# Attention prologue and query path: q of two heads from one product, three places for q, the query weights held once

## The chip, the cores and the metric

The kernel runs on one core of one Trainium2 chip. The metric is the device time of one execution in microseconds (us); the figure compared is the median of three runs, 3264.82 us for the kernel before.

## What is computed

Four graph layers over 4096 nodes with 256 features, each followed by a residual and a layer norm. The change touches only the first, a masked attention with four heads of 64 features:

```python
qkv = x @ Wqkv + bqkv
q, k, v = jnp.split(qkv, 3, axis=-1)          # 4 heads of 64
scores = einsum('hnd,hmd->hnm', qh, kh) * SCALE + graph_bias * adj
scores = where(adj == 0, -1e9, scores)
out = einsum('hnm,hmd->hnd', softmax(scores), vh)
x = layernorm(x + (out @ Wout + bout))
```

Layers 2 to 4 (graph attention and two normalised adjacency products, the names with `gl_` in the trace) are the same code in both kernels.

## The kernel before

Layer 1 works on chunks of 256 query rows (16 chunks). Within a chunk it goes through the four heads; a chunk and head is a **unit** (64 units, number s = 4c + h). A unit has eight **beats** (j = 0 to 7). In each beat TensorE makes a 128 x 1024 piece of scores (4 matmuls, line 434) into the one score bank, VectorE reads that piece (line 667: adds the bias, takes the maximum, writes the piece out), ScalarE takes exponentials (line 566), TensorE transposes the probabilities (line 446), ScalarE copies them from PSUM (line 572), and every second beat TensorE multiplies them with the values (line 459). The score pieces run 14 beats ahead of the transposes, so pieces 6 and 7 of unit s+1 are made in beats 0 and 1 of unit s, and piece 0 of unit s+2 in beat 2. There is one score bank, so TensorE cannot begin a piece until VectorE has read the one before.

Scores are made at higher precision than one pass gives: keys are stored as a high part on 64 partitions and a low part on the other 64, so that one product over 128 partitions takes both. `q` has two parts: part 0 is the high part of q on both halves of the partitions, part 1 the low part on both. To get q on both halves the weight `wq` is stored with each head's 64 columns twice, and `make_q` (line 417, two matmuls of 128x256 outputs) makes one head's q twice, side by side. ScalarE's `keep_q` (line 555) writes the rounded high part with the bias added, and VectorE's `finish_q` (line 651) writes the remainder. One such trio runs per unit: `make_q` at the end of beat 7, `keep_q` and `finish_q` at beat 0 of the next unit, in each engine's program ahead of that beat's other work. The q made at the start of unit s is that of unit s+2; `q` has two places, used in turn.

Each engine's order is the order of its program as written; the engines wait for one another on semaphores (`q_made`, `q_hi`, `q_lo`, `score_made`, `score_read`). Chunks 1 to 14 run in a hardware loop whose body holds two chunks, so each engine branches back after every second chunk.

Before the units comes a prologue of eight runs of 512 rows that makes keys and values (lines 380, 389, 398, 620, 630), with the masks and the bias of the first chunk made between (lines 638, 646). SyncE's queue issues the loads in the order written: the run's rows (line 293), the weights, `wq` (line 309), `wo` and `bq` (lines 313, 316), two bias pieces (line 287), and then the rows of run 2 and later, one bias piece behind each. In the prologue q of head 0 is made in run 2 and q of head 1 in run 3.

## Time and profile before

| | us |
|---|---|
| median of three runs (lowest 3263.9, highest 3267.38) | 3264.82 |
| the profiled execution, its own time | 3269.12 |
| its span, first to last instruction | 3267.4 |
| TensorE (PE) busy | 3152.6 (96%) |
| VectorE (DVE) busy | 1985.6 (61%) |
| ScalarE (ACT) busy | 2035.3 (62%) |
| GpSimd (POOL) busy | 384.5 (12%) |
| mean granted TensorE clock | 0.988 |

PE busy is the time in which some matmul is under way, PEld the time of weight loads beside it. Matmuls are pipelined and their ends modelled, so the distance from one group's start to the next group's start is the better measure of what a group costs; a group written as x16 is sixteen matmuls in a row. A time in square brackets behind a row is how long the engine stood idle ahead of it, and what ended that. The layer that the change touches takes the span from 0 to about 1697 us: the prologue to about 117, the units from there.

### The profile page before, as it was taken

To read this page: it belongs to the slowest core of one execution; us is meant where nothing else is said; L and a number is where in the kernel's file an instruction comes from. 1 tells how busy PE (TensorE), PEld (TensorE's weight loads), DVE (VectorE), ACT (ScalarE), POOL (GpSimd) and SP (SyncE) were. 2 spreads that over 40 slices of the span, in tenths; PEclk is the share of its full clock that TensorE was granted. 3 is DMA by queue.
4 is the path that set the end of the run, shared out by engine and by line. 5 is a ranking of instruction groups with operands and counts; after the bars stand their busy time and mean duration, and the time that the engine had idled before them with its cause. 6 is when DMAs were issued, how large, how long until landed. Compare 5 with 4: busy or idle time off the path is not lost. (4 is left out here: it accounts for less than half of the span.)

```text
span 3267.4 us, 49649 instructions
## 1 busy us (share of the span) xinstructions
PE 3152.6 (96%) x17764; PEld 2299.0 (70%) x17764; DVE 1985.6 (61%) x3432; ACT 2035.3 (62%) x3113; POOL 384.5 (12%) x206
## 2 busy tenths in 40 slices
PE   7899999999999999999977999999999999999998
PEld 5677777777777777777755555555588888778886
DVE  5666666566665666655627977776444444555554
ACT  3577777777777767777755777776555555533332
POOL 2100000000000000000005555555000000000000
PEclk9999999999999999999988999999999999999999
DMA  5223333223332233332225333331588778855551
GB/s 169 70 76 98 103 102 92 68 85 101 101 103 76 76 95 101 101 101 64 85 88 218 135 117 147 134 131 49 175 295 301 275 272 299 294 210 208 206 187 71
DMA packets 154655, 463.87 MB, mean 142 GB/s; under 512 B 15632, under 2 KB 50960, under 8 KB 138000
## 3 DMA queue, kind: packets, MB, share of 16 engines
q1 hardware_dynamic: 148112, 439.40, 39.9%
q0 software_dynamic: 6272, 20.98, 2.1%
q8 instruction: 155, 2.54, 0.3%
q14 instruction: 116, 0.95, 0.1%
HBM read 372.25 MB, written 88.08 MB: 141 GB/s over the span
## 5 line engine op out<-in xcount | busy, mean ns | idle before, releaser
L667 DVE CUSTOM_DVE_ANT_0 at_probs<-at_score,at_bias 128x1024 f32<-128x1024 f32 x508 | 621.9, 1224 | 444.2 <-PE at_score L434 436.4
L572 ACT ACTIVATE at_pT<-at_turn 128x1024 f32<-128x1024 f32 x512 | 521.6, 1019 | 286.8 <-PE at_turn L446 286.6
L434 PE MATMUL at_score<-kT,at_q 128*128 128x512 f32 x2032 | 613.1, 423 | 23.5 <-DVE at_maxima L667 16.4
L566 ACT ACTIVATE at_probs<-at_probs,at_minus_max 128x1024 f32<-128x1024 f32 x512 | 584.8, 1142 | 6.5 <-DVE at_minus_max L672 6.3
L459 PE MATMUL at_o<-at_pT,at_values 128*64 128x256 f32 x4096 | 498.3, 385 | 0.0
L446 PE MATMUL at_turn<-at_ident,at_probs 128*128 128x128 f32 x4096 | 489.1, 273 | 0.0
L446 PEld LDWEIGHTS at_turn<-at_ident,at_probs 128*128 128x128 f32 x4096 | 462.3, 140 | 35.6 <-issue 1.9
L1202 PE MATMUL gl_upper<-gl_early,gl_first_wh 128*128 128x512 f32 x1024 | 462.9, 595 | 1.4 <-ACT gl_early L1367 1.4
L434 PEld LDWEIGHTS at_score<-kT,at_q 128*128 128x128 f32 x2032 | 352.7, 188 | 126.9 <-DVE at_maxima L667 53.3
L459 PEld LDWEIGHTS at_o<-at_pT,at_values 128*64 128x64 f32 x4096 | 271.4, 136 | 202.4 <-issue 91.3
L1574 DVE TENSOR_TENSOR gl_lo<-gl_quad,gl_hi 128x512 fp32r<-128x512 f32 x256 | 175.2, 691 | 249.1 <-ACT gl_kept_kept L1393 247.9
L1202 PEld LDWEIGHTS gl_upper<-gl_early,gl_first_wh 128*128 128x128 f32 x1024 | 185.4, 191 | 186.8 <-issue 185.1
L944 POOL TENSOR_SCALAR gl_first_weights<-gl_first_weights 128x1024 f32<-128x1024 f32 x63 | 262.0, 4159 | 279.4 <-ACT gl_first_weights L1349 279.1
L1383 ACT ACTIVATE gl_hi<-gl_quad 128x512 fp32r<-128x512 f32 x256 | 152.7, 597 | 195.3 <-PE gl_quad L1227 195.2
L1404 ACT ACTIVATE gl_split<-gl_units 128x1024 fp32r<-128x1024 f32 x128 | 134.6, 1059 | 199.9 <-PE gl_quad L1283 199.9
L1243 PE MATMUL gl_upper<-gl_hi,gl_rows_hi 128*128 128x512 f32 x512 | 224.9, 439 | 11.8 <-DVE gl_lo L1574 9.4
L1367 ACT ACTIVATE gl_early<-gl_quad 128x1024 f32<-128x1024 f32 x128 | 130.9, 1023 | 160.3 <-PE gl_quad L1186 160.3
L1581 DVE TENSOR_TENSOR gl_split<-gl_units,gl_split 128x1024 fp32r<-128x1024 f32 x128 | 155.2, 1224 | 123.6 <-ACT gl_split L1404 123.6
L1281 PE MATMUL gl_quad<-gl_split,gl_rows_hi 128*128 128x512 f32 x512 | 201.6, 394 | 5.6 <-DVE gl_split L1581 5.6
L1245 PE MATMUL gl_upper<-gl_hi,gl_rows_lo 128*128 128x512 f32 x512 | 202.4, 395 | 0.0
L1244 PE MATMUL gl_upper<-gl_lo,gl_rows_hi 128*128 128x512 f32 x512 | 201.4, 393 | 0.0
L1283 PE MATMUL gl_quad<-gl_split,gl_rows_lo 128*128 128x512 f32 x512 | 199.9, 390 | 0.0
(128 smaller groups left out, 3916.2 us busy)
## 6 DMA issues: line engine op xcount, KB each, us to landing
at_bias<-in_adj SPq DMA_DIRECT2D x128, 512.0 KB, 5.2
at_values<-v_heads SPq DMA_DIRECT2D x256, 256.0 KB, 3.1
gl_first_weights<-in_adj SPq DMA_DIRECT2D x32, 2048.0 KB, 7.9
gl_units<-in_adj SPq DMA_DIRECT2D x32, 2048.0 KB, 9.6
adjT<-gl_kept_kept SPq DMA_DIRECT2D x64, 1024.0 KB, 9.6
gl_units<-adjT SPq DMA_DIRECT2D x64, 1024.0 KB, 5.0
gl_early<-x SPq DMA_DIRECT2D x24, 512.0 KB, 7.7
x<-gl_early POOLq DMA_DIRECT2D x16, 512.0 KB, 4.4
```

The costliest lines, as they stand in the source:

```text
L434: last = pe.matmul(place[:, at], q[:, h % 2, part, t * P:(t + 1) * P], kT[:, h, col:col + BANK], start=part == 0, stop=part == 1)
L446: last = pe.transpose(turn_bank[j % 2][:, a * CN + t * P:a * CN + (t + 1) * P], probs[:, k, t, m * P:(m + 1) * P], ident[:])
L459: last = pe.matmul(o_bank[side * HD:(side + 1) * HD, 0:CN], values[:, q, a, :], pT[:, slot, a % GROUP * CN:(a % GROUP + 1) * CN], start=q ...
L566: act.activation(part, part, ACT.Exp, bias=minus_max[:, k, t:t + 1], scale=1.0, accum_out=sums[:, k, t, pp:pp + 1]).then_inc(prob_ready, 1)
L572: act.activation(pT[:, j % PT_SLOTS, :], turn_bank[j % 2][:], ACT.Copy).then_inc(pT_ready, 1)
L667: dve.tensor_tensor_reduce(out=probs[:, k, t, at], in0=place[:], in1=bias[:, t, at], scale=SCALE, scalar=LOWEST, op0=ALU.add, op1=ALU.max, ...
L944: eng.tensor_scalar(part, part, 0.0, NO_EDGE, ALU.is_le, ALU.mult).then_inc(masked, 1)
L1202: last = pe.matmul(out_bank1[c % 2][half], wh[:, m * D + half * P:m * D + (half + 1) * P], pT[:, g % PT_RING, part * CN:(part + 1) * CN], ...
L1243: pe.matmul(out_bank2[half], rows_hi[:, at], hi2[:, slot, :], start=first, stop=False)
L1244: pe.matmul(out_bank2[half], rows_hi[:, at], lo2[:, slot, :], start=False, stop=False)
L1245: last = pe.matmul(out_bank2[half], rows_lo[:, at], hi2[:, slot, :], start=False, stop=final)
L1281: pe.matmul(out_bank3[c % 2][half], rows_hi[:, at], block_hi, start=first, stop=False)
```

## The change

`make_q` is called for every second unit and makes q of two heads in one pair of matmuls, head h on partitions 0 to 63 and head h+1 on 64 to 127; `wq` loses its doubled columns and is one load instead of four, `bq` two loads instead of eight. `keep_q` becomes two ScalarE instructions of 64 partitions each. `finish_q` becomes two VectorE instructions for each head, one that writes the low part on the head's own half, one that writes the high part, rounded anew, on the other half; for the first head of the pair they stand ahead of the read of beat 0, for the second behind the read of beat 1. The other half of part 1 is zero, written once by `clear_q`. `q` has three places, since the two heads of a pair are written together. In the prologue both heads' q are made in run 2.

```diff
-        q = sp.sb("q", [P, 2, 2, CN], F32R)
+        q = sp.sb("q", [P, 3, 2, CN], F32R)
-        wq = sp.sb("wq", [P, DH, H, 2 * HD])
+        wq = sp.sb("wq", [P, DH, D])
...
+        def q_place(h):
+            return 1 + h // 2 if h % 2 else 0
+        def halves(e):
+            return slice(e * HD, (e + 1) * HD), slice((1 - e) * HD, (2 - e) * HD)
...
-            for half in range(DH):
-                for copy in range(2):
-                    sync.dma_start(wq[:, half, :, copy * HD:(copy + 1) * HD],
-                                   w_rows[:, half, 0:D].rearrange("p (h e) -> p h e", h=H))\
-                        .then_inc(const_loaded, 16)
+            sync.dma_start(wq[:], w_rows[:, :, 0:D]).then_inc(const_loaded, 16)
+            for pair in range(H // 2):
+                sync.dma_start(bq[:, pair:pair + 1], bqkv[pair * P:(pair + 1) * P].rearrange("(e o) -> e o", o=1))\
+                    .then_inc(const_loaded, 16)
...
-                    last = pe.matmul(mixed_bank[:, 0:CN], wq[:, half, h, :], xT[:, half, :],
+                    last = pe.matmul(mixed_bank[:, 0:CN], wq[:, half, h * HD:(h + 2) * HD], xT[:, half, :],
...
-                        last = pe.matmul(place[:, at], q[:, h % 2, part, t * P:(t + 1) * P],
+                        last = pe.matmul(place[:, at], q[:, q_place(h), part, t * P:(t + 1) * P],
...
-                if u == 3:
-                    pe.wait_ge(q_lo, 1)
-                    make_q(0, 1)
...
-                    if j == 7 and not (last and h + 3 >= H):
+                    if j == 7 and h % 2 and not (last and h + 3 >= H):
                         wait(pe, acc_ready, s)
                         make_q(*unit_after(c, h, 3))
...
             def keep_q(c, h):
                 u = H * c + h
-                act.wait_ge(q_made, u + 1)
+                act.wait_ge(q_made, H // 2 * c + h // 2 + 1)
                 wait(act, score_made, BEATS * (u - 1))
-                act.activation(q[:, h % 2, 0, :], mixed_bank[:, 0:CN], ACT.Identity, bias=bq[:, h:h + 1])\
-                   .then_inc(q_hi, 1)
+                for e in range(2):
+                    rows, others = halves(e)
+                    act.activation(q[rows, q_place(h + e), 0, :], mixed_bank[rows, 0:CN], ACT.Identity,
+                                   bias=bq[rows, h // 2:h // 2 + 1]).then_inc(q_hi, 1)
...
+            def clear_q():
+                dve.wait_ge(ident_made, 2)
+                for h in (0, 1, 3):
+                    rows, others = halves(h % 2)
+                    for t in range(CT):
+                        dve.tensor_scalar(q[others, q_place(h), 1, t * P:(t + 1) * P], ident[others, :], 0.0, None, ALU.mult)
+            def finish_q(c, h, e):
+                if e == 0:
+                    dve.wait_ge(q_hi, H * c + h + 2)
+                rows, others = halves(e)
+                place, bias_row = q_place(h + e), bq[rows, h // 2:h // 2 + 1]
+                dve.scalar_tensor_tensor(out=q[rows, place, 1, :], in0=mixed_bank[rows, 0:CN], scalar=bias_row,
+                                         in1=q[rows, place, 0, :].bitcast(F32), op0=ALU.add, op1=ALU.subtract)
+                dve.tensor_scalar(q[others, place, 0, :], mixed_bank[rows, 0:CN], bias_row, None, ALU.add)\
                    .then_inc(q_lo, 1)
...
-                if u in (2, 3):
-                    finish_q(0, u - 2)
+                if u == 2:
+                    for e in range(2):
+                        finish_q(0, 0, e)
...
-                    if j == 0 and not (last and h + 2 >= H):
-                        finish_q(*unit_after(c, h, 2))
+                    if j == 0 and h % 2 == 0 and not (last and h + 2 >= H):
+                        finish_q(*unit_after(c, h, 2), 0)
                     if not (last and h + (j + AHEAD) // BEATS >= H):
                         read_scores(*unit_after(c, h, (j + AHEAD) // BEATS), (j + AHEAD) % BEATS)
+                    if j == 1 and h % 2 == 0 and not (last and h + 2 >= H):
+                        finish_q(*unit_after(c, h, 2), 1)
```

So a unit boundary is now of one of two kinds. At the start of a unit of **odd** h nothing of q is done. At the start of a unit of **even** h there is one pair of matmuls, as before, two ScalarE instructions instead of one, and four VectorE instructions instead of one.

TensorE around the start of a unit of h = 3 (an odd one), before (at_o is the product with the values, at_mixed<-at_xT,at_wq the product that makes q):

```order
L434 MATMUL at_score<-kT,at_q 128x512 x4
L459 MATMUL at_o<-at_pT,at_values 64x256 x8
L417 MATMUL at_mixed<-at_xT,at_wq 128x256 x2
L434 MATMUL at_score<-kT,at_q 128x512 x4
L446 MATMUL at_turn<-at_ident,at_probs 128x128 x16
```

and now:

```order
L440 MATMUL at_score<-kT,at_q 128x512 x4
L465 MATMUL at_o<-at_pT,at_values 64x256 x8
L440 MATMUL at_score<-kT,at_q 128x512 x4
L452 MATMUL at_turn<-at_ident,at_probs 128x128 x16
```

The product for q is gone there; at the start of an even unit the five rows stand as before.

VectorE at the start of a unit of h = 2 (an even one; at_masked and at_bias are the mask and bias of the next chunk, `ISA` with at_score is the read of a score piece), before:

```order
L638 TENSOR_SCALAR at_masked<-at_bias 128x1024
L651 SCALAR_TENSOR_TENSOR at_q<-at_mixed,at_bq,at_q 128x256
L667 ISA at_probs,at_maxima<-at_score,at_bias 128x1024
L667 ISA at_maxima 128x1
L672 TENSOR_REDUCE at_minus_max<-at_maxima 128x1
L646 SCALAR_TENSOR_TENSOR at_bias<-at_bias,at_gain,at_masked 128x1024
```

and now, up to the read of beat 2:

```order
L666 SCALAR_TENSOR_TENSOR at_q<-at_mixed,at_bq,at_q 64x256 [waits at_q_hi]
L668 TENSOR_SCALAR at_q<-at_mixed,at_bq 64x256
L683 ISA at_probs,at_maxima<-at_score,at_bias 128x1024 [waits at_score_made,at_turned]
L683 ISA at_maxima 128x1
L688 TENSOR_REDUCE at_minus_max<-at_maxima 128x1 [waits at_score_read]
L649 SCALAR_TENSOR_TENSOR at_bias<-at_bias,at_gain,at_masked 128x1024 [waits at_masked_ready]
L683 ISA at_probs,at_maxima<-at_score,at_bias 128x1024 [waits at_score_made]
L683 ISA at_maxima 128x1
L688 TENSOR_REDUCE at_minus_max<-at_maxima 128x1 [waits at_score_read]
L666 SCALAR_TENSOR_TENSOR at_q<-at_mixed,at_bq,at_q 64x256
L668 TENSOR_SCALAR at_q<-at_mixed,at_bq 64x256
L641 TENSOR_SCALAR at_masked<-at_bias 128x1024 [waits at_bias_ready,at_adj_loaded3]
```

Ahead of the read of beat 0 two instructions stand where one stood, and two more stand between the read of beat 1 and the mask of the next chunk.

SyncE's queue in the prologue, before (at_probs<-in_x is the load of a run's rows, the second such row that of run 2):

```order
L306 DMA at_xs<-in_x 128x2x256
L309 DMA at_wq<-in_L_gnn_Wqkv 128x4x64 x4
L313 DMA at_wo<-in_L_gnn_Wout 64x4x256
L316 DMA at_bq<-in_L_gnn_bqkv 64x1 x4
L313 DMA at_wo<-in_L_gnn_Wout 64x4x256
L316 DMA at_bq<-in_L_gnn_bqkv 64x1 x4
L318 DMA at_bo<-in_L_gnn_bout 128x256
L319 DMA at_gain<-in_L_gnn_graph_bias 128x1
L287 DMA at_bias<-in_adj 128x1024 x2
L293 DMA at_probs<-in_x 128x4x256
```

and now:

```order
L316 DMA at_xs<-in_x 128x2x256
L317 DMA at_wq<-in_L_gnn_Wqkv 128x2x256
L319 DMA at_bq<-in_L_gnn_bqkv 128x1 x2
L322 DMA at_wo<-in_L_gnn_Wout 64x4x256 x2
L324 DMA at_bo<-in_L_gnn_bout 128x256
L325 DMA at_gain<-in_L_gnn_graph_bias 128x1
L297 DMA at_bias<-in_adj 128x1024 x2
L303 DMA at_probs<-in_x 128x4x256
```

The load of run 2 stands behind nine fewer issues.

## Rows read from the trace of the kernel before

**Rows 1.** Busy time by engine from first steady beat to last unit: stretch, length, engines, PEclk.

```profile
124.50:1690.00 1565.50, 1554.39 (x10700) 1158.03 (x10700) 980.48 (x1808) 1123.99 (x1657) 21.82 (x30) 1.00 0.30 89
```

**Rows 2.** Timeline, start of an even unit (h = 2), beats 0 to 3.

```profile
462.68 1.13 PE L417 MATMUL at_mixed<-at_xT,at_wq 128*128 128x256 f32 x4
...
463.46 1.28 PE L434 MATMUL at_score<-kT,at_q 128*128 128x512 f32 x4
463.93 0.47 ACT L555 ACTIVATE at_q<-at_mixed,at_bq 128x256 fp32r<-128x256 f32 x1 [1.69 <-PE at_mixed L417]
464.30 1.14 ACT L566 ACTIVATE at_probs<-at_probs,at_minus_max 128x1024 f32<-128x1024 f32 x1
...
464.43 0.48 DVE L651 SCALAR_TENSOR_TENSOR at_q<-at_mixed,at_bq,at_q 128x256 fp32r<-128x256 f32 x1 [1.15 <-ACT at_q L555]
...
464.93 1.23 DVE L667 CUSTOM_DVE_ANT_0 at_probs<-at_score,at_bias 128x1024 f32<-128x1024 f32 x1
...
466.24 1.17 PE L434 MATMUL at_score<-kT,at_q 128*128 128x512 f32 x4
...
468.97 0.69 DVE L638 TENSOR_SCALAR at_masked<-at_bias 128x1024 bf16<-128x1024 f32 x1
...
470.62 1.23 DVE L667 CUSTOM_DVE_ANT_0 at_probs<-at_score,at_bias 128x1024 f32<-128x1024 f32 x1 [0.95 <-PE at_score L434]
...
471.92 1.17 PE L434 MATMUL at_score<-kT,at_q 128*128 128x512 f32 x4
```

**Rows 3.** Timeline, start of the odd unit behind it (h = 3).

```profile
485.91 1.22 DVE L667 CUSTOM_DVE_ANT_0 at_probs<-at_score,at_bias 128x1024 f32<-128x1024 f32 x1
...
487.12 1.13 PE L417 MATMUL at_mixed<-at_xT,at_wq 128*128 128x256 f32 x4
```

**Rows 4.** Timeline, start of an even unit (h = 0) behind the loop's branch.

```profile
413.83 1.19 PE L434 MATMUL at_score<-kT,at_q 128*128 128x512 f32 x4 [1.08 <-issue]
...
415.22 1.23 DVE L667 CUSTOM_DVE_ANT_0 at_probs<-at_score,at_bias 128x1024 f32<-128x1024 f32 x1 [1.34 <-PE at_score L434]
```

**Rows 5.** Timeline, start of another odd unit (h = 3), where the read came late.

```profile
387.68 1.28 PE L434 MATMUL at_score<-kT,at_q 128*128 128x512 f32 x4
...
389.43 1.23 DVE L667 CUSTOM_DVE_ANT_0 at_probs<-at_score,at_bias 128x1024 f32<-128x1024 f32 x1 [0.28 <-issue]
...
390.71 1.19 PE L434 MATMUL at_score<-kT,at_q 128*128 128x512 f32 x4
```

**Rows 6.** Groups of instructions by line and shape: busy us, mean ns.

```profile
L542 ACT ACTIVATE kT<-at_turn,at_probs 64x512 fp32r<-64x512 f32 x32 | 21.8, 682 | 43.5 <-PE at_turn L389 43.1
L1598 DVE TENSOR_SCALAR gl_early<-gl_upper,gl_inv_deg 128x256 f32<-128x256 f32 x32 | 13.9, 478 | 11.4 <-PE gl_upper L1257 11.4
L620 DVE SCALAR_TENSOR_TENSOR kT<-at_turn,at_probs,kT 64x512 fp32r<-64x512 f32 x32 | 24.0, 750 | 40.1 <-ACT kT L542 39.4
```

**Rows 7.** Timeline, pairs of instructions without a wait between them, merged.

```profile
13.95 1.39 ACT L542 ACTIVATE kT<-at_turn,at_probs 64x512 fp32r<-64x512 f32 x2 [6.04 <-PE at_turn L389]
...
15.45 1.53 DVE L620 SCALAR_TENSOR_TENSOR kT<-at_turn,at_probs,kT 64x512 fp32r<-64x512 f32 x2 [15.45 <-ACT kT L542]
...
402.80 0.88 DVE L699 SCALAR_TENSOR_TENSOR at_acc<-at_mixed,at_inv_sum,at_acc 128x256 f32<-128x256 f32 x2
```

**Rows 8.** Timeline of the prologue.

```profile
5.37 5.63 SPq L309 DMA_DIRECT2D at_wq<-in_L_gnn_Wqkv  x4
...
20.04 0.43 SPq L293 DMA_DIRECT2D at_probs<-in_x  x1
...
27.18 1.30 PE L380 MATMUL at_turn<-at_ident,at_probs 128*128 128x128 f32 x8 [2.98 <-DMA at_probs<-in_x]
...
28.27 3.41 PE L389 MATMUL at_turn<-at_probs 128*128 128x512 f32 x4
...
33.68 1.88 PE L389 MATMUL at_turn<-at_probs 128*128 128x512 f32 x4
```

**Rows 9.** Busy time by engine in the prologue, runs 2 and 3, columns as in the first group.

```profile
43.06:52.36 9.30, 7.19 (x30) 4.72 (x29) 8.96 (x11) 3.97 (x6) 3.05 (x4) 0.97 0.61 181
```

More of the change, by code:

```diff
@@ L185, in layer0_attention @@
         bo = sp.sb("bo", [P, D])
-        bq = sp.sb("bq", [P, H])
+        bq = sp.sb("bq", [P, H // 2])
         gain = sp.sb("gain", [P, 1])
@@ L249, in layer0_attention @@
         WEIGHT_LOADS = 6
-        CONST_LOADS = 2 * DH + 2 + 2 * H + 1 + 1
+        CONST_LOADS = 7
         def chunks(eng, body):
@@ L314, in _ @@
                     .then_inc(const_loaded, 16)
-                for h in range(H):
-                    sync.dma_start(bq[copy * HD:(copy + 1) * HD, h:h + 1],
-                                   bqkv[h * HD:(h + 1) * HD].rearrange("(e o) -> e o", o=1)).then_inc(const_loaded, 16)
             sync.dma_start(bo[:], bout.rearrange("(a d) -> a d", a=1).to_broadcast([P, D])).then_inc(const_loaded, 16)
@@ L517, in body @@
                         else:
-                            pe.wait_ge(q_lo, s + 3)
+                            pe.wait_ge(q_lo, s + 4 - h % 2)
                         project(s - 1, before[1])
@@ L547, in keep_xT @@
                 act.wait_ge(x_turned, c + 1)
-                wait(act, q_made, H * c)
+                wait(act, q_made, H // 2 * c)
                 act.activation(xT[:].rearrange("p a n -> p (a n)"), mixed_bank[:], ACT.Copy).then_inc(xT_ready, 1)
@@ L590, in _ @@
                     keep_q(0, 0)
-                if u == 3:
-                    keep_q(0, 1)
             for i in range(EXP_AHEAD):
@@ L647, in make_bias @@
                                          op0=ALU.mult, op1=ALU.add).then_inc(bias_ready, 1)
-            def finish_q(c, h):
-                dve.wait_ge(q_hi, H * c + h + 1)
-                dve.scalar_tensor_tensor(out=q[:, h % 2, 1, :], in0=mixed_bank[:, 0:CN], scalar=bq[:, h:h + 1],
-                                         in1=q[:, h % 2, 0, :].bitcast(F32), op0=ALU.add, op1=ALU.subtract)\
+            def clear_q():
[12 more added lines that the diff above has]
+                dve.tensor_scalar(q[others, place, 0, :], mixed_bank[rows, 0:CN], bias_row, None, ALU.add)\
                    .then_inc(q_lo, 1)
@@ L702, in add_step @@
                 last.then_inc(acc_ready, 1)
+            clear_q()
             dve.wait_ge(weights_loaded, 16 * WEIGHT_LOADS)
@@ L731, in body @@
                     has_before = not is_first(c, h)
-                    if j == 0 and not (last and h + 2 >= H):
-                        finish_q(*unit_after(c, h, 2))
+                    if j == 0 and h % 2 == 0 and not (last and h + 2 >= H):
+                        finish_q(*unit_after(c, h, 2), 0)
                     if not (last and h + (j + AHEAD) // BEATS >= H):
                         read_scores(*unit_after(c, h, (j + AHEAD) // BEATS), (j + AHEAD) % BEATS)
+                    if j == 1 and h % 2 == 0 and not (last and h + 2 >= H):
+                        finish_q(*unit_after(c, h, 2), 1)
                     if j == 1 and h == 1:
```

## The prediction

> **What bounds the kernel now.** I read first the busy times by stage. From the first steady beat to the last unit TensorE is busy 1554.4 of 1565.5 us at the full granted clock, while VectorE is busy for 980 and ScalarE for 1124 [rows 1]. So in the units, nearly half of the span, TensorE sets the time, and whatever takes work from it there is worth its full length, unless TensorE then waits for something else. The timeline of a unit's start shows that such a wait is near. The product for q starts at 462.68 and the next score piece at 463.46, so it costs 0.78 us of TensorE. ScalarE writes the high part from 463.93 to 464.40, VectorE the low part from 464.43, and the read of the score piece, which could have begun about then, starts behind it at 464.93 and ends at 466.16; TensorE, which had sixteen transposes to make meanwhile, starts the next piece at 466.24 [rows 2]. How much room is that? In another unit the read came 0.28 us late for a reason of VectorE's own; there TensorE started 0.06 us behind the end of the read (389.43 + 1.22 = 390.65, then 390.71), and the distance between the two pieces, 2.78 us in the even unit above (463.46 to 466.24), was 3.03 [rows 2, 5]. So 0.06 us is the least distance from read to matmul, the usual 0.08 leaves a slack of only 0.02 us, and any delay of VectorE at this place beyond that is a delay of TensorE. That is the view on which the forecast hangs: this change takes time from TensorE at one unit's start and gives VectorE and ScalarE more to do, ahead of that same read, at the next.
>
> **TensorE's saving.** Of the products for q in the units those at the start of units s = 1, 3, ..., 61 go: 31. Each gives 0.78 us [rows 2]: **-24.2**. At those starts the read of beat 0 also loses the q work ahead of it, so nothing on VectorE takes the saving back, with one exception: at h = 3 the read of beat 7 ends at 485.91 + 1.22 = 487.13, TensorE may follow at 487.19, and without the product it would be there at 487.12 [rows 3]. That is 0.07 at each of 15 units: **+1.0**. And in seven of the h = 3 units the 0.28 us hiccup of VectorE stood between q and the read, where it cost TensorE 3.03 - 2.78 = 0.25 [rows 2, 5]. With no q ahead, VectorE is idle before that read, long enough to cover it: **-1.8**.
>
> **The even starts.** There the product stays, at the same place. ScalarE writes 64 partitions twice instead of 128 once. The trace before shows no such q instruction; durations go by the elements of a partition, so I take 0.475 for each. How soon does the second start? Behind q the exponential starts 0.37 after it [rows 2], an overlap; the two 64-partition key writes take 1.39 together at 0.68 each, no overlap [rows 6, 7]. The second is the same kind, PSUM to two halves of the partitions, so I take 0.50, with 0.37 as the lower end. VectorE waits for both, and then does two instructions instead of one ahead of the read. The first is as long as today's, 0.48; for the second, a tensor_scalar from PSUM, the nearest is the 128x256 one of the later layers, 0.478 [rows 6]. Do they overlap? Two kinds of rows differ: the accumulator's pair, both from partition 0, takes 0.88 for two of 0.48, an overlap of 0.08; the key pair, which goes from half to half, takes 1.53 for two of 0.75, a gap of 0.03 [rows 6, 7]. The new pair goes from half to half, so: 0.48 + 0.03 + 0.48 + 0.02 = 1.01 from the start of q to the read, where now it is 0.50 (464.43 to 464.93). The read is thus 0.50 + 0.51 = 1.01 us later, and TensorE stalls 1.01 - 0.03 = 0.98, the 0.03 being the mean slack.
>
> The Trainium skill (VectorE: DVE Perf Modes, "Two Vector instructions with no wait between them") says that an instruction whose input or output starts at another group of 32 partitions than the one before is held until all earlier ones have ended. By that rule each of the four new instructions is held, as I count them; were they to overlap like the accumulator's pair, the delay would be 0.2 us shorter. The key pair agrees with the rule.
>
> How many such starts? The q of s = 2, 4, ..., 60 is handled at 30 of them (that at the start of s = 0 falls into the end of the prologue, where VectorE waits for TensorE's score piece behind q). At six of these, where the loop of two chunks branches back, TensorE is late anyhow: its score piece starts only 1.1 us and more later than elsewhere, and VectorE sits idle 1.34 us between q and the read, which covers 1.01 [rows 4]. I count the remaining 24: 24 x 0.98 = **+23.5**.
>
> The second head's two instructions follow the read of beat 1 and need 1.01 too. In h = 2 the 0.69 us mask of the next chunk stands there as well, and what is left before the read of beat 2 is 0.95 us of idle time; that read ends at 471.85 and TensorE starts at 471.92, no slack [rows 2]. So 1.01 + 0.03 - 0.95 = 0.1 at 15 units: **+1.5**. In h = 0 there is no mask, so 0.95 + 0.69 = 1.6 us of idle time hide them. Without that idle time they would cost 1 us each. Wait for q by the matmuls themselves: the first head's is complete two beats before its first piece, the second's eight beats.
>
> ScalarE's later exponentials are 0.5 us late at even starts; it is idle 441 us of the stage [rows 1], and the transposes they feed are five beats on. Nothing there.
>
> **The prologue.** SyncE's queue issues the load of run 2 at 20.04, and TensorE idles 2.98 us for it at 27.18; right behind that wait four matmuls take 3.41, later ones 1.88 [rows 8]. The four `wq` issues alone hold the queue for 5.63 us [rows 8]; one remains, and bq's issues go from eight to two. The load is then issued at least 4.2 us earlier (three quarters of 5.63), more than the idle time: -(2.98 + 1.53) = **-4.5**. In run 2 VectorE, busy 8.96 of 9.30 us there [rows 9] and so the bound, now finishes both heads: four instructions for one, 2 x 1.02 - 0.51 = **+1.5**; in run 3 it loses one, **-0.5**. Clearing the zeros is six instructions of 64x128 while VectorE has nothing until 15.45 [rows 7]: nothing; without that cover at most six times a 256-wide one, 2.9 us. The loads of `wq` and `bq` land before their use at run 2 either way.
>
> **Sum.** Units: -24.2 + 1.0 - 1.8 + 23.5 + 1.5 = 0.0. Prologue: -4.5 + 1.5 - 0.5 = -3.5. Together -3.5 us on the profiled execution's 3269.1 us (a span of 3267.4 and 1.7 around it). That execution stands 4.3 above the median of the three runs, 3264.8; from the median the forecast is **3261 us**. A measurement of this kernel can tell about 0.2%, 6.5 us: this is within it.
>
> **Bounds.** Lower end of the even start: ScalarE's second after 0.37, VectorE's pair in 0.88 like the accumulator's, so 0.37 + 0.38 - 0.03 = 0.72 of stall, 24 x 0.72 = 17.3; with the 0.1 and 0.07 terms gone the units come to -8.7 and the whole to -12.2: 3252.6; with the spread of the runs, 3251. Upper end: a prologue that gains nothing but its extra 1.0, and 0.2 instead of 0.1 in h = 2: 0 + 1.0 + 1.5: 3267, and 2 us for the spread of the runs: 3269.
>
> **Rivals.**
> 1. *The saving stays whole.* The read at even starts has room, or the stalls are swallowed by later slack: -24.2 - 3.5 = 28 us less, 3237. For it: VectorE is busy for only 63% of the stage. Against it: the 0.25 us that TensorE lost for a read late by 0.28 [rows 5], and no place behind it where TensorE, nearly never idle, could catch up. 0.04.
> 2. *The new instructions overlap.* The lower bound above, 3253, about a third of the saving kept. For it: the accumulator's pair; against it: the two key pairs [rows 7]. Together with a larger gain in the prologue, since every load behind `wq` moves forward, this is the way to faster by over 0.2%: 0.22.
> 3. *Slower: the second head is not covered.* If the two instructions behind the read of beat 1 find no idle time, each of the 30 starts costs up to 1 us more. It decides where the idle time before the read of beat 2 falls under the 1.01 they take; at h = 2 it is 0.95 already [rows 2], and 0.5 us more of VectorE work there (longer 64-partition instructions, or the hiccup of 0.28) gives 15 x 0.5 = 7.5: 3269; all uncovered, 15 x 1.0 + 9 x 0.8 = 22: 3283. For it: the thin margin; against it: in h = 0 there are 1.6 us, and the first stall of 0.98 does not eat this idle time, since TensorE's next piece is late by as much. 0.12.
> 4. *The forecast:* saving and stalls cancel, the prologue's gain is what shows: 0.62.
>
> Faster by over 0.2% holds the first two, 0.26; same 0.62; slower 0.12. The range 3251 to 3269 takes in the bounds.
>
> **What would show it.** In the trace of the changed kernel: no product for q between values and scores at odd starts, and the distance there shorter by 0.78; at even starts the distance between the two score pieces 3.75 instead of 2.78, with TensorE's wait put down to the read, 24 times; behind the branch no change in that distance; two `keep_q` starts 0.50 apart; 1.0 from the first q instruction on VectorE to the read; run 2's transposes without their wait at about 24. The forecast is wrong if the even distance stays under 3.3 (overlap), if h = 2 shows a second stall over 0.3 in beat 2, or if the prologue ends as late as now.

## The result, and the profile after

The changed kernel takes **3259.82 us** (median of 20 runs, 3257.49 to 3262.41), the kernel before 3265.42 (20 runs, 3259.95 to 3268.04): a ratio of 0.9983, 95% interval [0.9976, 0.9989]. That is 5.6 us or 0.17% less; the forecast was 3.5 less, at 3261. The profiled execution of the changed kernel has a span of 3259.1 us against 3267.4. Of these 8.3 us, 5.7 are gone by the start of the last units (the read that opens unit 61 comes at 1627.23 instead of 1632.89); the other 2.6 lie in layers 2 to 4, whose code is the same. From the last score read to the end the profile before has 1608.4, the changed kernel 1605.8 and the kernels of the experiments 1603.8 to 1606.7, so this is a difference between executions.

On the page of the profile after, the lines on the busy times and on the score product (a score piece's matmuls are now line 440, its weight loads PEld), and the same two on the score product from the page before (line 434):

```profile
PE 3128.8 (96%) x17636; PEld 2272.1 (70%) x17636; DVE 2019.2 (62%) x3502; ACT 2038.1 (63%) x3113; POOL 384.6 (12%) x206
...
L440 PE MATMUL at_score<-kT,at_q 128*128 128x512 f32 x2032 | 611.3, 422 | 38.9 <-DVE at_maxima L683 30.9
...
L440 PEld LDWEIGHTS at_score<-kT,at_q 128*128 128x128 f32 x2032 | 349.8, 188 | 160.9 <-DVE at_maxima L683 87.5
```

```profile
L434 PE MATMUL at_score<-kT,at_q 128*128 128x512 f32 x2032 | 613.1, 423 | 23.5 <-DVE at_maxima L667 16.4
...
L434 PEld LDWEIGHTS at_score<-kT,at_q 128*128 128x128 f32 x2032 | 352.7, 188 | 126.9 <-DVE at_maxima L667 53.3
```

TensorE is busy 23.8 us less (before 3152.6) and the span is 8.3 shorter: most of the work that went came back as waiting. The idle time ahead of the score product rose from 23.5 to 38.9 us, and nearly all of the rise (16.4 to 30.9) was ended by the read of the score piece, on VectorE. Where it waits is seen in the timeline of the changed kernel, the same even unit's start (h = 2) as in [rows 2]:

```profile
458.27 1.13 PE L423 MATMUL at_mixed<-at_xT,at_wq 128*128 128x256 f32 x4
...
459.05 1.28 PE L440 MATMUL at_score<-kT,at_q 128*128 128x512 f32 x4
459.54 0.97 ACT L560 ACTIVATE at_q<-at_mixed,at_bq 64x256 fp32r<-64x256 f32 x2 [1.70 <-PE at_mixed L423]
...
460.53 0.48 DVE L666 SCALAR_TENSOR_TENSOR at_q<-at_mixed,at_bq,at_q 64x256 fp32r<-64x256 f32 x1 [1.64 <-ACT at_q L560]
461.03 0.48 DVE L668 TENSOR_SCALAR at_q<-at_mixed,at_bq 64x256 fp32r<-64x256 f32 x1
461.54 1.23 DVE L683 CUSTOM_DVE_ANT_0 at_probs<-at_score,at_bias 128x1024 f32<-128x1024 f32 x1
...
462.82 1.19 PE L440 MATMUL at_score<-kT,at_q 128*128 128x512 f32 x4 [0.75 <-DVE at_maxima L683]
...
465.67 0.49 DVE L666 SCALAR_TENSOR_TENSOR at_q<-at_mixed,at_bq,at_q 64x256 fp32r<-64x256 f32 x1
466.17 0.49 DVE L668 TENSOR_SCALAR at_q<-at_mixed,at_bq 64x256 fp32r<-64x256 f32 x1
466.69 0.69 DVE L641 TENSOR_SCALAR at_masked<-at_bias 128x1024 bf16<-128x1024 f32 x1
467.42 1.23 DVE L683 CUSTOM_DVE_ANT_0 at_probs<-at_score,at_bias 128x1024 f32<-128x1024 f32 x1
```

Read it downwards. ScalarE's two writes fill 459.54 to 460.51; VectorE waits for both, and has two instructions of its own ahead of the read, which starts at 461.54; TensorE's next piece starts at 462.82, 3.77 us behind the one before, where it was 2.78 [rows 2]. The forecast said 3.75. At beat 1 the second head's pair and the mask stand in a row from 465.67 to 467.38, and the read of beat 2 starts right behind them, with no idle time left.

The odd starts, h = 3 (to be held against [rows 3]) and then h = 1, TensorE in the changed kernel:

```profile
482.06 1.95 PE L465 MATMUL at_o<-at_pT,at_values 128*64 128x256 f32 x16
...
484.01 1.20 PE L440 MATMUL at_score<-kT,at_q 128*128 128x512 f32 x4
```

```profile
431.92 1.95 PE L465 MATMUL at_o<-at_pT,at_values 128*64 128x256 f32 x16
433.80 1.20 PE L440 MATMUL at_score<-kT,at_q 128*128 128x512 f32 x4
434.83 1.91 PE L452 MATMUL at_turn<-at_ident,at_probs 128*128 128x128 f32 x16
```

and the same h = 1 start in the kernel before:

```profile
437.47 1.13 PE L417 MATMUL at_mixed<-at_xT,at_wq 128*128 128x256 f32 x4
438.25 1.27 PE L434 MATMUL at_score<-kT,at_q 128*128 128x512 f32 x4
439.36 1.91 PE L446 MATMUL at_turn<-at_ident,at_probs 128*128 128x128 f32 x16
```

From the start of the values' product to that of the score piece it is 1.95 us at h = 3 and 1.88 at h = 1: the 0.07 that the forecast had for the read of beat 7 at h = 3. Between score piece and transposes lie 1.11 us behind a product for q, and 1.03 without one (439.36 - 438.25, 434.83 - 433.80). So the product's price was 0.78 to the next start and 0.08 more inside the piece that followed it.

The prologue of the changed kernel, SyncE's queue and then TensorE, against [rows 8]:

```profile
5.38 1.58 SPq L317 DMA_DIRECT2D at_wq<-in_L_gnn_Wqkv  x1
...
11.71 0.48 SPq L303 DMA_DIRECT2D at_probs<-in_x  x1
...
23.68 1.04 PE L386 MATMUL at_turn<-at_ident,at_probs 128*128 128x128 f32 x8
...
24.55 1.88 PE L395 MATMUL at_turn<-at_probs 128*128 128x512 f32 x4
```

Run 2's load is issued 8.33 us earlier, its transposes start without a wait, and the matmuls behind them take 1.88 instead of 3.41. The slow ones of the kernel before ran, behind 2.98 us in which TensorE stood idle, at a granted clock of 0.54 (28.30 to 31.60 us), for the most part the lower of its two levels, 1.2 of 2.4 GHz; in the changed kernel the clock is 1.00 there (24.60 to 26.40).

One more measure carries the rest. The read of a score piece exists in all kernels, so the distance from one read's start to the next can be laid side by side, beat by beat, from the first read of the loop (118.84 us before, 114.36 now) to the last read of the last unit. Sums of the differences:

| place | forecast | measured |
|---|---|---|
| 16 starts of h = 1: no product | 16 x -0.78 | 16 x -0.85 |
| 15 starts of h = 3: no product | 8 x -0.71, 7 x -0.96 | 8 x -0.79, 7 x -1.06 |
| 24 even starts | 24 x +0.98 = 23.5 | 24 x +1.00 = 24.1 |
| six even starts behind the branch | 0 | +0.6 |
| beat 1 to 2 of h = 2, second head | 15 x +0.10 = 1.5 | 15 x +0.19 = 2.8 |
| all other beats | 0 | -1.3 |
| units together | 0.0 | -1.2 |
| prologue, to the first read of the loop | -3.5 | -4.5 |

### The profile page after: what moved, and what is told of

It reads as the page before. It is cut to its first block and busy times, and to the rows that moved or that the text cites. A ratio compares the mean times of both kernels' runs of the same rounds, so it can differ in the third digit from the quotient of the medians.

```text
span 3259.1 us, 49353 instructions
## 1 busy us (share of the span) xinstructions
PE 3128.8 (96%) x17636; PEld 2272.1 (70%) x17636; DVE 2019.2 (62%) x3502; ACT 2038.1 (63%) x3113; POOL 384.6 (12%) x206
## 5 line engine op out<-in xcount | busy, mean ns | idle before, releaser
L440 PE MATMUL at_score<-kT,at_q 128*128 128x512 f32 x2032 | 611.3, 422 | 38.9 <-DVE at_maxima L683 30.9
```

The lines of the kernel that those rows point to most:

```text
L440: last = pe.matmul(place[:, at], q[:, q_place(h), part, t * P:(t + 1) * P], kT[:, h, col:col + BANK], start=part == 0, stop=part == 1)
```

## The experiments

Each kernel below was timed beside the kernel before on the same chip; ratios are to that.

### The second head's wait taken out of the stall

`finish_q` of each head waits for that head's high part alone:

```diff
-                if e == 0:
-                    dve.wait_ge(q_hi, H * c + h + 2)
+                dve.wait_ge(q_hi, H * c + h + e + 1)
```

> The changed kernel, but VectorE's first pair of q instructions waits for ScalarE's first half only, the second pair for the second half. Theory (each microsecond ahead of the read of beat 0 at an even start is a microsecond of TensorE): the wait for ScalarE's second instruction, 0.50 us, goes; the even distance between score pieces falls from 3.77 to 3.27 at 24 starts, 12 us less than the changed kernel, about 3248. Rival (ScalarE's second write is beside VectorE's first pair anyway, or the slack behind swallows it): 3260, the distance as in the changed kernel.

Measured: 3248.07 us, ratio 0.995 [0.9934, 0.9965]. VectorE in the timeline of this kernel, the same unit start:

```profile
456.97 0.97 ACT L560 ACTIVATE at_q<-at_mixed,at_bq 64x256 fp32r<-64x256 f32 x2 [1.69 <-PE at_mixed L423]
...
457.47 0.48 DVE L665 SCALAR_TENSOR_TENSOR at_q<-at_mixed,at_bq,at_q 64x256 fp32r<-64x256 f32 x1 [1.15 <-ACT at_q L560]
457.96 0.48 DVE L667 TENSOR_SCALAR at_q<-at_mixed,at_bq 64x256 fp32r<-64x256 f32 x1
458.47 1.23 DVE L682 CUSTOM_DVE_ANT_0 at_probs<-at_score,at_bias 128x1024 f32<-128x1024 f32 x1
```

VectorE starts 0.50 behind ScalarE's first write, while the second is still under way, and the distances between reads at the even starts fall from 4.48 and 4.86 to 3.98 and 4.37. So the share of ScalarE's second write in the stall is 0.50 us, as the sum of the forecast had it.

### The product kept

TensorE makes a product at the odd starts too, with nobody to use it:

```diff
+                    if j == 7 and h % 2 == 0 and not (last and h + 3 >= H):
+                        wait(pe, acc_ready, s)
+                        for half in range(DH):
+                            pe.matmul(mixed_bank[:, 0:CN], wq[:, half, 0:P], xT[:, half, :],
+                                      start=half == 0, stop=half == DH - 1)
```

> The changed kernel with TensorE making an unused product for q at the odd starts, where it was before; nothing reads it. Theory (the product costs TensorE its full 0.78 us there): 31 x 0.78 = 24 us more than the changed kernel, less 1.0 since the h = 3 starts wait 0.07 there now: about 3283, slower than the kernel before by 18. Rival (at odd starts TensorE waits for something else, so the removed product gave nothing and the small gain is all prologue): 3260, no change.

Measured: 3288.78 us, ratio 1.0072 [1.0056, 1.0087], 29 us above the changed kernel where 23 were expected. Per start it is +0.85 to +0.87 at h = 1 and +0.79 at h = 3, 25.6 in all. Another 1.6 came at the entrance of the units (the first distance 3.75 instead of 2.67, the one ahead of them 0.55 longer), which only this kernel and the last one below show; what it is stays open, and the remaining 1.8 is not placed.

### The loads alone, in the kernel before

```diff
             sync.dma_start(xs[:], x_tiles[:, 0:CT, :]).then_inc(x_loaded, 16)
+            for i in range(2):
+                load_bias(0, i)
+            load_run(2)
             for half in range(DH):
...
-            for i in range(2):
-                load_bias(0, i)
-            for u in range(2, RUNS):
+            load_bias(0, 2)
+            for u in range(3, RUNS):
```

> The kernel before with nothing changed but the order of SyncE's queue: two bias pieces and the load of run 2 stand ahead of the loads of wq, wo and bq. Theory (the change's gain in the prologue is the earlier load of run 2): TensorE's wait of 2.98 us at 27 us and the slow matmuls behind it go, the prologue ends 4.5 us earlier, 3261 against 3265.4. Rival (VectorE in runs 2 and 3 takes the gain back): under 1.5 us.

Measured: 3259.42 us, ratio 0.9984 [0.9975, 0.9993], as much as the whole change brought. SyncE's queue and TensorE in run 2 (its transposes are line 382 here):

```profile
7.45 0.55 SPq L293 DMA_DIRECT2D at_probs<-in_x  x1
...
23.89 1.04 PE L382 MATMUL at_turn<-at_ident,at_probs 128*128 128x128 f32 x8
```

The transposes start without a wait, so the order of the loads by itself takes it away. The first read of the loop comes at 111.80, 7.0 us earlier than before (expected 4.5) and 2.6 earlier than in the changed kernel; the units are as before (-0.5 us over all of them). Of the 7.0, 5.0 are there when run 2's first key write comes; most of the rest lies in runs 3 and 4, which vary by as much among kernels that do the same work in them.

### Both heads' q behind a read

```diff
-                    if j == 0 and h % 2 == 0 and not (last and h + 2 >= H):
-                        finish_q(*unit_after(c, h, 2), 0)
...
-                    if j == 1 and h % 2 == 0 and not (last and h + 2 >= H):
-                        finish_q(*unit_after(c, h, 2), 1)
+                    if j < 2 and h % 2 == 0 and not (last and h + 2 >= H):
+                        finish_q(*unit_after(c, h, 2), j)
```

The bias part that stood at beat 0 of h = 2 goes one beat ahead (beat 15 of the chunk takes two).

> The changed kernel with VectorE's first pair of q instructions behind the read of beat 0 instead of ahead of it; so that this beat has room, the next chunk's bias part of the first beat of h = 2 moves one beat forward. Theory (the stall comes from the q work standing ahead of the read): the even distance returns from 3.77 to 2.78 at 24 starts, 23.5 us less than the changed kernel, about 3236. Rival (the stall moves to the next read, since one score bank leaves no room for 1.0 us anywhere): 3255 to 3260, with the second or third distance longer by what the first one loses.

Measured: 3236.76 us, ratio 0.991 [0.9895, 0.9925].

```profile
455.57 1.27 PE L440 MATMUL at_score<-kT,at_q 128*128 128x512 f32 x4
456.06 0.97 ACT L560 ACTIVATE at_q<-at_mixed,at_bq 64x256 fp32r<-64x256 f32 x2 [1.69 <-PE at_mixed L423]
...
457.04 1.23 DVE L683 CUSTOM_DVE_ANT_0 at_probs<-at_score,at_bias 128x1024 f32<-128x1024 f32 x1 [0.31 <-PE at_score L440]
458.35 1.17 PE L440 MATMUL at_score<-kT,at_q 128*128 128x512 f32 x4
458.42 0.48 DVE L666 SCALAR_TENSOR_TENSOR at_q<-at_mixed,at_bq,at_q 64x256 fp32r<-64x256 f32 x1
```

The read starts as soon as the score piece is there, 1.47 us behind the piece's start, which is also the distance in the kernel before (463.46 to 464.93 [rows 2]): there the q work of one head ended just in time and cost nothing. TensorE goes on 2.78 us after the piece before, and the q work lies in VectorE's idle time behind the read. The even starts lose 1.01 us each, all that the change had added, and those of h = 0, where no bias part was moved, as much as those of h = 2. Where the saving went is thus shown: it is the q work ahead of the read, half of it ScalarE's, half VectorE's.

### Reads first and loads first

The kernel with both heads' q behind a read, and in it the order of the loads-alone kernel (two bias pieces and run 2's load ahead of `wq`).

> The changed kernel with both edits that came out faster: every finish_q behind a read, and the first two bias pieces and run 2's load issued ahead of wq, bq, wo, bo and gain. Theory (the even starts cost VectorE's and ScalarE's q work ahead of the read, and the prologue is set by when run 2's load is issued; the two are independent): the even distances stay at 3.46 and 3.87, the first read of the loop comes at 112 to 113 us instead of 114.4 (111.8 with the old q work, plus up to 1.0 for the second head's two instructions in run 2), and the time is 3237 - 2 = about 3235 us. Rival (behind the shorter loads of the changed kernel the prologue is already bound by VectorE, so the earlier load gives nothing more): 3237, first read at 114.4.

Measured: 3235.86 us, ratio 0.9905 [0.989, 0.9921]; the first read of the loop at 114.86, no earlier than in the changed kernel. The rival held: an earlier load brings nothing once run 2's transposes don't wait.

### The changed kernel with more loads

Four loads for `wq`, and eight for `bq` among those of `wo`, in the order of before; of the diff the first part:

```diff
-            sync.dma_start(wq[:], w_rows[:, :, 0:D]).then_inc(const_loaded, 16)
+            for half in range(DH):
+                for copy in range(2):
+                    sync.dma_start(wq[:, half, copy * P:(copy + 1) * P].rearrange("p (h e) -> p h e", h=H),
+                                   w_rows[:, half, copy * P:(copy + 1) * P].rearrange("p (h e) -> p h e", h=H))\
+                        .then_inc(const_loaded, 16)
```

> The changed kernel with its four-issue wq and eight-issue bq put back (wq in four loads, each row in four pieces of 32 columns, bq in eight loads of 32 rows, in the old order among wo; the same bytes as the changed kernel's). Theory (the prologue's gain is the shorter queue alone): run 2's load is issued at 18 to 20 us instead of 11.7, the transposes of run 2 wait about 2 to 3 us again, the first read of the loop comes at 118 to 120 instead of 114.4, and the time is 3260 + 5 = 3265 us; the units are as in the changed kernel. Rival (the prologue's gain comes from q of one product instead of two, and from the clearing and the merged q work in run 2): first read at 114 to 115, 3260.

Measured: 3259.97 us, ratio 0.9981 [0.9972, 0.999]; first read of the loop at 115.77. These shorter issues took 3.24 us for `wq` (before 5.63 [rows 8]), run 2's load went out at 16.03, and nothing waited. The test missed its place: it did not make the load late.

### Eight loads

The same with `wq` in eight loads.

> The changed kernel with wq in eight loads and bq in eight (same bytes as the changed kernel's): run 2's load is issued at about 19 us instead of 11.7 (16.0 with four and eight). Theory (the prologue's gain is when run 2's load is issued, and only past about 17 does it cost anything): run 2's transposes wait 2 to 3 us again and the matmuls behind them are slow, first key write of run 2 on VectorE at 36 to 37.5 instead of 32.3, first read of the loop at 118 to 119.5, 3264 us. Rival (something else of the change made the prologue shorter): first read at 114 to 116, 3260.

Measured: 3261.47 us, ratio 0.9986 [0.9977, 0.9995]; first read at 113.81. SyncE's queue, and TensorE's transposes of run 2 with their weight loads:

```profile
18.07 0.43 SPq L303 DMA_DIRECT2D at_probs<-in_x  x1
...
24.90 0.86 PEld L391 LDWEIGHTS at_turn<-at_ident,at_probs 128*128 128x128 f32 x8 [0.18 <-DMA at_probs<-in_x]
24.96 1.04 PE L391 MATMUL at_turn<-at_ident,at_probs 128*128 128x128 f32 x8
```

Issued at 18.07, the load is just in time: a wait of 0.18 us. Issued at 20.04 it cost 2.98 and slow matmuls [rows 8]. So my expectation was wrong by those two microseconds. As far as these two kernels tell, the place of the loss is bounded, between 18 and 20 us, and 6.4 us of earlier issue (11.71 against 18.07) gained nothing that shows. The first read of the loop varies between 113.8 and 115.8 among the eleven kernels with the changed prologue, two of them with more loads and two with the loads in another order; differences of a microsecond there say nothing.

### One half for both instructions

The second VectorE instruction of the pair's first head writes to the half of the partitions that it reads; the high part of that head is then missing on the other half (`clear_q` puts zeros there). The second head's pair waits for the first's, which has long ended by then.

```diff
...
+                else:
+                    dve.wait_ge(q_lo, H * c + h + 1)
...
-                dve.tensor_scalar(q[others, place, 0, :], mixed_bank[rows, 0:CN], bias_row, None, ALU.add)\
+                copy = q[rows, q_place(h + 1), 0, :] if e == 0 else q[others, place, 0, :]
+                dve.tensor_scalar(copy, mixed_bank[rows, 0:CN], bias_row, None, ALU.add)\
```

> The changed kernel, in which the high copy of the pair's first head is written to the half of the partitions that it is read from (to a row of the place beside it) and not to the other half; so the first head's scores lack the high part on the other half, and the second head's pair waits for the first's, which ended two beats before. Theory (an instruction that starts at another group of partitions than the one before is held until all earlier ones have ended): the two instructions of the first head, now both within one half, overlap as the accumulator's pair does, 0.42 to 0.45 between their starts instead of 0.50, the read follows 0.93 to 0.95 from the first start instead of 1.01 or, where it too begins without being held, less; the even distances are 0.05 to 0.2 shorter than 4.48 and 4.86, 24 times, 1 to 5 us: 3255 to 3259. Rival (the distance is that of the instructions' kind): 0.50 and 1.01 as before, 3260.

Measured: 3253.36 us, ratio 0.9962 [0.9947, 0.9977].

```profile
460.16 0.48 DVE L670 SCALAR_TENSOR_TENSOR at_q<-at_mixed,at_bq,at_q 64x256 fp32r<-64x256 f32 x1 [1.64 <-ACT at_q L560]
460.56 0.47 DVE L673 TENSOR_SCALAR at_q<-at_mixed,at_bq 64x256 fp32r<-64x256 f32 x1
460.95 1.21 DVE L688 CUSTOM_DVE_ANT_0 at_probs<-at_score,at_bias 128x1024 f32<-128x1024 f32 x1
```

Starts 0.40 and 0.39 apart instead of 0.50 and 0.51: both the second instruction and the read overlap what is ahead of them, the read follows 0.79 behind the first start instead of 1.01, and the even distances are 0.21 shorter, 24 times, 5.0 us. The crossing between halves is what costs it. The Trainium skill (VectorE: DVE Perf Modes, "Two Vector instructions with no wait between them") has this as its rule, that an instruction whose operands start at another group of 32 partitions than those before is held until they have ended; the trace agrees, with 0.10 to 0.12 us for each of the two.

### Parts later, both places

To the reads-first, loads-first kernel two edits: `finish_q` of the second head in run 3 of the prologue, and the next chunk's first mask at beat 13 instead of 12, because of a wait that the trace of the changed kernel shows in each chunk at h = 1:

```profile
450.68 0.69 DVE L641 TENSOR_SCALAR at_masked<-at_bias 128x1024 bf16<-128x1024 f32 x1 [1.27 <-DMA at_bias<-in_adj]
...
452.57 1.22 PE L440 MATMUL at_score<-kT,at_q 128*128 128x512 f32 x4 [0.25 <-DVE at_maxima L683]
```

```diff
-    BIAS_PARTS = {12: 1, 13: 1, 14: 2, 15: 2, 17: 1, 18: 2, 19: 1, 20: 1, 21: 1, 22: 2, 23: 1, 24: 1}
+    BIAS_PARTS = {13: 1, 14: 2, 15: 2, 17: 1, 18: 2, 19: 1, 20: 2, 21: 1, 22: 2, 23: 1, 24: 1}
```

> The kernel of both edits (reads first, loads first) with two more: in the prologue the second head's finish_q moved from run 2 to run 3, and the first mask of the next chunk moved one beat later (beat 13 of the chunk instead of 12, 20 takes two parts instead of one), since at beat 12 it waits 1.27 us for its bias piece and the read behind it is late. Theory: the distance from beat 4 to beat 5 of h = 1 falls from 3.7 to 4.0 to about 3.4 (the turn of x, 0.66, is left in it), 15 times 0.25 to 0.5, 4 to 7 us; the split gives 0 to 1 us: about 3229 us in all. Rival 1 (the two parts at beat 20 delay the read of beat 5 in h = 2 by as much): 3234, with that distance up by 0.3. Rival 2 (the split gives 1.0 back in run 2 and takes it in run 3): first read of the loop as without the split.

Measured: 3251.76 us, ratio 0.9956 [0.9943, 0.997], 16 us slower than without. The h = 1 units gained 0.4 each, but those of h = 2 lost 1.5. VectorE there, beat 4:

```profile
471.75 0.88 DVE L717 SCALAR_TENSOR_TENSOR at_acc<-at_mixed,at_inv_sum,at_acc 128x256 f32<-128x256 f32 x2
472.53 1.28 DVE L651 SCALAR_TENSOR_TENSOR at_bias<-at_bias,at_gain,at_masked 128x1024 f32<-128x1024 f32 x1
473.92 0.69 DVE L643 TENSOR_SCALAR at_masked<-at_bias 128x1024 bf16<-128x1024 f32 x1
474.53 1.22 DVE L685 CUSTOM_DVE_ANT_0 at_probs<-at_score,at_bias 128x1024 f32<-128x1024 f32 x1
```

Two parts behind the accumulator's pair hold the read until 3.93 us after the one before, instead of 2.68; and the longer part that came to stand at beat 1 of h = 2, behind the second head's pair, made that beat 3.80 instead of 3.21. The third rival's mechanism, VectorE's work around the second head left uncovered, is thus real, at a place that the change itself did not load so far. With `finish_q` split, run 2 was 1.1 us shorter (by the first key writes of the runs, 12.52 to 11.38) and runs 3 and 4 together 0.9 longer; the first read moved by 0.3 us, nothing that can be told.

### The mask at beat 13, with the part there

The kernel of reads first, with only `12: 1, 13: 1` made `13: 2`.

> The kernel with every finish_q behind a read (3236.8 us), with the next chunk's first mask one beat later (beat 13 of the chunk, together with the part that is there, instead of beat 12 where it waits for its bias piece); the parts of h = 2 stay where they were. Theory (the wait for the bias piece costs h = 1 0.3 to 0.5 us per chunk and the h = 2 parts were what made the kernel with parts moved in both places slower): h = 1 falls from 25.2 to 24.8, h = 2 stays at 23.87, 15 times 0.4, about 3231 us. Rival (two parts at beat 13 delay the read of beat 6 by what is gained): h = 1 at 25.2 or above, 3237 to 3245.

Measured: 3231.8 us, ratio 0.9897 [0.9882, 0.9912]. From the read of beat 0 to that of the next unit, the h = 1 units fell from about 25.25 to 24.81, those of h = 2 stayed: 7.0 us over the chunks in the profile, where the medians differ by 5.0.

### The mask away from the second head

In that kernel `17: 1` goes and `19: 1` becomes `19: 2`.

> The faster kernel (finish_q behind the reads, first mask at beat 13) with the mask taken away from behind the second head's finish_q at beat 1 of h = 2 (beat 17 of the chunk: none; beat 19 takes two parts instead of one). Theory (at h = 2 the second head's two instructions and the mask together outlast the idle time by 0.2, 15 times 0.2 = 3 us): the distance from beat 1 to beat 2 of h = 2 falls from 3.21 to 3.01, beat 3 has 0.68 us of idle time for a mask of 0.69, so h = 2 falls from 23.87 to 23.6 to 23.7 and the time to 3228 to 3229 us. Rival (VectorE's work of h = 2 is the bound over several beats, and the 0.2 comes back at beats 2 to 4): h = 2 stays at 23.8 to 23.9, 3232.

Measured: **3226.81 us**, ratio 0.9879 [0.9862, 0.9896], the lowest median of all. The distance from beat 1 to beat 2 of h = 2 fell from 3.21 to 3.01 (3.0 us over 15 units), and beats 2 to 4 together stayed as long. The second head's pair and the mask were what made the 0.2. Of the 5.0 us between this median and the one above only these 3.0 are placed, and the intervals of the two ratios overlap.

## Why the forecast came out near, step by step

**TensorE's saving, -25.0 forecast, -27.4 measured.** Mis-sized. I priced a product at its distance to the next start, 0.78 [rows 2], and overlooked that the score piece behind it takes 0.08 longer, 1.11 instead of 1.03. The kernel with the product kept pays 0.85 to 0.87 for it again. The loss of 0.07 at h = 3, where the read of beat 7 ends last, was there, but it took from 0.86 and left 0.79. The seven hiccups went, as forecast.

**The even starts, +23.5 forecast, +24.1 measured.** The mechanism and its parts hold: 0.50 from ScalarE's second write (shown by the first experiment), 0.51 from VectorE's second instruction, of which 0.2 is the two holds (shown by the one-half kernel); all 1.01 go when the work stands behind the read. The forecast counted four held instructions. The first of them starts behind 1.64 us of idle time, so nothing was left to hold it; held are the second one and the read behind it. The branch covered it at the six starts of [rows 4], but for 0.6 in sum.

**The second head, +1.5 forecast, +2.8 measured.** Mis-sized: 0.19 for each h = 2 and not 0.10. The forecast had 1.01 for the two instructions, and they take more. VectorE around the read of beat 1, before (the mask behind it starts at 468.97 [rows 2]) and in the changed kernel (the rows behind it are shown above):

```profile
467.61 1.23 DVE L667 CUSTOM_DVE_ANT_0 at_probs<-at_score,at_bias 128x1024 f32<-128x1024 f32 x1
...
468.88 0.16 DVE L672 TENSOR_REDUCE at_minus_max<-at_maxima 128x1 f32<-128x4 f32 x1
```

```profile
464.21 1.22 DVE L683 CUSTOM_DVE_ANT_0 at_probs<-at_score,at_bias 128x1024 f32<-128x1024 f32 x1
...
465.48 0.16 DVE L688 TENSOR_REDUCE at_minus_max<-at_maxima 128x1 f32<-128x4 f32 x1
```

Before, the mask started 1.36 us behind the read's start, 0.07 ahead of the end of the small reduction in front of it (469.04). Now the pair's first instruction starts at 465.67, behind the end of that reduction (465.64), and the mask at 466.69, 2.48 behind the read's start. So the pair pushes the mask back by 1.12, and 1.12 + 0.03 - 0.95 = 0.20. The overlap that was lost at the first instruction, which starts at partition 64, looks like one more hold of the kind that the one-half kernel undid elsewhere; no run undid this one. In h = 0 nothing showed, as forecast.

**ScalarE, nothing forecast.** No beat behind the even starts became longer in h = 0.

**The prologue, -3.5 forecast, -4.5 measured.** By the first key writes of the runs on VectorE: run 2's came 5.25 earlier (forecast 4.5; the transposes, 1.04 instead of 1.30, and 0.36 that run 1 already had are most of the rest), run 2 was 1.51 longer (forecast 1.5), run 3 was 0.16 longer where I had it 0.5 shorter, and run 4 was 0.88 shorter, which I had not. Run 2's length is firm, 12.4 to 12.5 us in all ten kernels that make both heads' q there and 11.0 in the two with the old q work. Runs 3 and 4 are not: together they take 23.2 to 25.8 among those ten (25.05 in the changed kernel, 25.77 before), so one execution can show neither the 0.5 nor these differences. The first reads of 113.8 to 115.8 likewise make the prologue's gain 3.0 to 5.0 against the one profile of the kernel before, and the forecast lies within that. That run 2's transposes lost their wait because the load went out earlier is shown in the kernel before by the loads alone. In the changed kernel it rests on the timeline: no run there made the load as late as 20 us, so that side was not undone. What makes runs 3 and 4 vary stays open. The kernel with the loads alone reaches its first read 2.6 us earlier than the changed one: 1.5 of that is run 2, and 1.0 lies in runs 3 and 4 (24.03 against 25.05), within their spread.

**The sum.** Two terms were too small on opposite sides, 2.4 of saving and 2.5 of stalls; with 1.3 less in the other beats (mostly h = 1, where the mask waits for its bias piece and varies from chunk to chunk) and the prologue's 1.0 the first layer came 2.2 us below the forecast. That the two mis-sized terms cancelled was luck: either of them alone would have moved the sum by about 2.5, where the whole gain forecast was 3.5. Of the rivals, that the saving stays whole needed another order of VectorE's program (3236.8, where I had put it at 3237); the overlap of the new instructions needed both on one half; it then gave 0.21 per start on VectorE alone, where the lower bound had 0.13 for VectorE and 0.13 for ScalarE.

## What to carry to other kernels

Work taken from the engine that sets the time is worth its length only until the next engine's wait stands in its place: before pricing it, follow the buffer (here the one score bank) to its reader, and see what stands ahead of that reader. If the replaced work can stand behind the read and not ahead of it, the place is worth nearly as much as the work: here the move behind the read gave 23 us (3259.8 to 3236.8), beside 27 that the removed products had taken, and the two moves of bias parts gave 10 more. An earlier transfer paid here up to the moment at which its reader was ready (an issue at 18.07 instead of 20.04), and then nothing that shows.

## What the hardware showed that was not expected

ScalarE's two 64-partition writes, from one half of the partitions and then the other, start 0.50 apart at 0.469 each, and the exponential behind them, back at partition 0, starts at 460.53, where the pair ends at 460.51: no overlap at either place. Behind the one 128-partition write the exponential started 0.37 after a start of 0.47 [rows 2]. The Trainium skill (ScalarE: Activation LUTs, "What ACT_TABLE_LOAD costs") gives an overlap of about 93 ns for activations back to back; that agrees with the second case, 0.10, and not with the first.

The same bytes of `wq` held SyncE's queue for 1.58 us in one load (the changed kernel), for 3.24 in four and 5.29 in eight (the two kernels with more loads), and for 0.76 and 0.87 in one load that stood behind three large ones (the two kernels with the loads first).
